# Second layers of sorted blocks with the gelu as stationary side, and their biases from a one-pass product

**Trace summary.** The page is one execution under the profiler, slowest core; times in us unless marked ns, Lnnn a source line. Parts: engine busy times, 40 slices in busy tenths (PEclk is TensorE's granted clock), DMA queues, the critical chain, the costliest instruction groups (busy, mean ns, idle before and its releaser), DMA issues.

```text
span 783.3 us, 18119 instructions
## 1 busy us (share of the span) xinstructions
PE 706.8 (90%) x5542; PEld 427.0 (55%) x5542; DVE 560.8 (72%) x1645; ACT 535.5 (68%) x1654; POOL 425.3 (54%) x474
## 2 busy tenths in 40 slices
PE   5999999999999999998999978569999999999970
PEld 3455655655655556555655545316666556666650
DVE  2576688788788777778788886626778677777760
ACT  1467676576576576676577666229998889998970
POOL 0310100176576575657576677403677767767774
PEclk9999999999999999999999995569999999999995
DMA  9667686566555564544544312396879979979630
GB/s 342 264 247 171 200 215 170 194 209 177 207 191 162 215 227 167 213 156 159 209 176 155 123 31 56 84 217 145 202 192 225 209 192 227 208 188 224 172 88 18
DMA packets 98021, 141.45 MB, mean 181 GB/s; under 512 B 51828, under 2 KB 87797, under 8 KB 93941
## 3 DMA queue, kind: packets, MB, share of 16 engines
q1 hardware_dynamic: 76437, 114.97, 48.6%
q10 hardware_dynamic: 9712, 14.33, 7.9%
q0 software_dynamic: 11776, 11.00, 5.2%
HBM read 123.60 MB, written 18.55 MB: 181 GB/s over the span
## 4 chain that ended last, share of the span: by engine, by line
PE 60%; DVE 17%; DMA 9%; ACT 5%; issue 4%; POOL 2%; SPq 2%; ACTq 0%; POOLq 0%; DVEq 0%
PE psum L476 12%; PE psum L515 6%; PE psum L501 6%; PE psum L612 4%; PE psum L685 4%; PE psum L667 3%; PE psum L697 3%; PE psum L489 3%; DMA out_sorted<-sorted_result,block_rows 3%; PE psum L658 3%; DMA block_pair<-store 3%; POOL out_sorted L1459 2%; PE psum L675 2%; DVE nmax L1207 2%; PE psum L544 2%
## 5 line engine op out<-in xcount | busy, mean ns | idle before, releaser
L1434 POOL DMA_INDIRECT store<-rows_all,row_at x192 | 199.3, 1038 | 61.4 <-issue 59.6
L1459 POOL DMA_INDIRECT out_sorted<-sorted_result,block_rows x176 | 174.1, 989 | 93.8 <-DVE sorted_result L1351 53.0
L476 PE MATMUL psum<-xt,tok_w_sb 128*64 128x392 f32 x768 | 154.1, 511 | 6.7 <-DMA xt<-x_in 6.7
L1446 POOL TENSOR_TENSOR h_store<-hidden_hi,hidden_lo 128x394 f32<-128x394 f32 x32 | 32.8, 1026 | 173.7 <-DVE hidden_lo L1310 129.5
L760 ACT ACTIVATE probs<-psum,nmax 99x197 f32<-99x197 f32 x256 | 107.3, 431 | 9.9 <-DVE nmax L1207 9.8
L870 ACT ACTIVATE pair_gelu<-psum,block_pair 128x128 f32<-128x128 f32 x352 | 98.0, 374 | 18.3 <-PE psum L687 17.0
L1207 DVE TENSOR_REDUCE nmax<-psum 99x2 f32<-99x394 f32 x128 | 69.0, 559 | 30.0 <-PE psum L489 29.6
L501 PEld LDWEIGHTS psum<-mats_sb,probs 99*99 99x99 f32 x512 | 54.1, 173 | 57.0 <-ACT probs L769 35.8
L501 PE MATMUL psum<-mats_sb,probs 99*99 99x99 f32 x512 | 70.2, 272 | 9.1 <-ACT probs L769 8.3
L1327 DVE SCALAR_TENSOR_TENSOR weighted<-psum,b_sb,wb 128x394 f32<-128x394 f32 x64 | 40.2, 628 | 50.9 <-PE psum L667 34.8
L476 PEld LDWEIGHTS psum<-xt,tok_w_sb 128*64 128x64 f32 x768 | 47.9, 137 | 51.7 <-issue 43.3
(11 more groups left out here) (185 smaller groups left out, 1511.2 us busy)
## 6 DMA issues: line engine op xcount, KB each, us to landing
xt<-x_in SPq DMA_DIRECT2D x31, 2352.0 KB, 9.3
block_pair<-store SPq DMA_DIRECT2D x176, 129.5 KB
wb<-w_rows ACTq DMA_DIRECT2D x32, 394.0 KB
block_rows<-store SPq DMA_DIRECT2D x176, 34.0 KB
store<-rows_all,row_at POOLq DMA_INDIRECT x192
out_sorted<-sorted_result,block_rows POOLq DMA_INDIRECT x176
xt<-x_in SPq DMA_DIRECT2D x3, 784.0 KB, 6.4
out_dense<-result ACTq DMA_DIRECT2D x7, 197.0 KB
```

Source lines behind the costliest of these rows:

```text
L476: last = nc.tensor.matmul(tok_bank[D * half:D * half + D, 0:2 * PATCHES], tok_w_sb[:, c, :], xt[p][:, c, half, :], start=(c == 0), stop=(c ...
L1434: nc.gpsimd.indirect_dma_start(sorted_rows, bass.IndirectOffsetOnAxis(row_at[:, u // BATCH, r:r + 1], 0), rows_all[:, u, m, :], None).then ...
L1459: nc.gpsimd.indirect_dma_start(out_sorted, bass.IndirectOffsetOnAxis(block_rows[s][:, ID:ID + 1].bitcast(u32), 0), sorted_result[s][:, :], ...
```

**Old kernel.**

| | before |
|---|---|
| time, median of 3 | 784.71 us |
| the profiled execution | 785.18 us, span 783.3 us |
| granted TensorE clock, mean | 0.95 |
| TensorE busy, 640 to 720 us | 77.85 of 80 us |
| ScalarE busy, 640 to 720 us | 73.47 of 80 us |
| VectorE busy, 640 to 720 us | 59.79 of 80 us |
| GpSimd busy, 640 to 720 us | 57.05 of 80 us |
| DMA engines, mean share, 640 to 720 us | 0.90 |

**Reference program.**

```
w = softmax of the two largest logits, spread over the 8 experts
for e in range(E):                       # E = 8, D = 64, H = 128
    h = gelu(xn @ W1[e] + b1[e])
    y_e = h @ W2[e] + b2[e]
    y = y + y_e * w_full[..., e, None]
```

**Patch.** The second layers of a block take the gelu (128 hidden by 128 tokens) as stationary side and the weights (128 hidden by 64 features) as moving side, so that the result has tokens in partitions. The bias of both experts is written first into the same place of PSUM, by a product of type f32r: its stationary side is a column of the pair's table that has ones in four places, repeated 128 times, its moving side the biases of all experts, split into a high and a low part. The step on ScalarE, the turn back and one round of the pipeline go. Two banks of PSUM alternate for the results.

```diff
@@ the set-up on VectorE (set_up_experts)
-                    dve.wait_ge(expert_weights_loaded, 16 * 5)
+                    dve.wait_ge(expert_weights_loaded, 16 * 6)
+                    nc.vector.tensor_copy(b2_hi[:, :], b2_rows_sb[:, :])
+                    done(nc.vector.memset(b2_parts[:, :].bitcast(f32), 0.0))
+                    nc.vector.tensor_copy(b2_parts[0:2 * E, :], b2_hi[0:2 * E, :].bitcast(f32))
+                    nc.vector.tensor_tensor(b2_parts[BLOCK:BLOCK + 2 * E, :], b2_rows_sb[BLOCK:BLOCK + 2 * E, :],
+                                            b2_hi[BLOCK:BLOCK + 2 * E, :].bitcast(f32), ALU.subtract)
...
@@ TensorE
                 def pair_second_layers(k):
                     pe.wait_ge(pair_gelu_ready, k + 1)
-                    wait(pe, pair_y_ready, k)
+                    wait(pe, sorted_ready, first_block(k - 1))
                     for n, b in enumerate(group(k)):
                         weights = block_pair[b % SLOTS]
+                        to = pair_y_banks[k % 2][:, n, :]
+                        picked = weights[:, 2 * P + 2:2 * P + 3].to_broadcast([P, P]).bitcast(f32r)
+                        nc.tensor.matmul(to, picked, b2_parts[:, :], start=True, stop=False)
                         for h in range(2):
-                            last = nc.tensor.matmul(pair_y_bank[D * h:D * h + D, n, :],
-                                                    weights[:, P + D * h:P + D * h + D],
-                                                    pair_gelu[k % 2][:, n, h, :], start=True, stop=True)
+                            last = nc.tensor.matmul(to[:, D * h:D * h + D], pair_gelu[k % 2][:, n, h, :],
+                                                    weights[:, P + D * h:P + D * h + D], start=False, stop=(h == 1))
                     last.then_inc(pair_y_done, 1)
-
-                def turn_back(k):
-                    pe.wait_ge(pair_y_ready, k + 1)
-                    wait(pe, sorted_ready, first_block(k))
-                    for n, b in enumerate(group(k)):
-                        last = nc.tensor.transpose(back_bank[:, n, :], pair_y[k % 2][:, n, :], identity)
-                    last.then_inc(back_done, 1)
...
-                for r in range(TURNS + SKEW + 4):
+                for r in range(TURNS + SKEW + 3):
...
-                    if 0 <= k - 4 < TURNS:
-                        turn_back(k - 4)
...
@@ ScalarE
-                def take_pair_y(k):
-                    act.wait_ge(pair_y_done, k + 1)
-                    wait(act, back_done, k - 1)
-                    for n, b in enumerate(group(k)):
-                        last = nc.scalar.activation(pair_y[k % 2][:, n, :], pair_y_bank[:, n, :], ACT.Identity,
-                                                    bias=block_pair[b % SLOTS][:, 2 * P + 2:2 * P + 3])
-                    last.then_inc(pair_y_ready, 1)
...
@@ VectorE
                 def add_low(k, n, b):
-                    dve.wait_ge(back_done, k + 1)
+                    dve.wait_ge(pair_y_done, k + 1)
...
-                    nc.vector.scalar_tensor_tensor(with_lo[b % 2][:, :], back_bank[:, n, 0:D], rows[:, W_LO:W_LO + 1],
+                    nc.vector.scalar_tensor_tensor(with_lo[b % 2][:, :], pair_y_banks[k % 2][:, n, 0:D], rows[:, W_LO:W_LO + 1],
...
-                    blocks_of_round(r - SKEW - 4, r - SKEW + 1)
+                    blocks_of_round(r - SKEW - 3, r - SKEW + 1)
...
@@ GpSimd (set_up_pairs)
-                        nc.gpsimd.tensor_copy(pair_bias[0:D, pairs, 2], b2_sb[0:D, i:i + 1].to_broadcast([D, some]))\
-                            .then_inc(pair_bias_ready, 1)
-                        pool.wait_ge(pair_bias_ready, 4 * i + 3)
-                        nc.gpsimd.tensor_copy(pair_bias[D:P, pairs, 2], b2_sb[D:P, i + 1:E]).then_inc(pair_bias_ready, 1)
-                        pool.wait_ge(pair_bias_ready, 4 * i + 4)
+                        pool.wait_ge(pair_bias_ready, 2 * i + 2)
+                    nc.gpsimd.tensor_copy(pair_bias[:, :, 2], bias_rows).then_inc(pair_bias_ready, 1)
...
@@ the arrays
+        np.any(part[:, None, None] == np.stack([low, E + high, 32 + low, 32 + E + high], axis=1)[None, :, :], axis=2),
     ], axis=1)
+    b2_rows = np.zeros((2, 32, 2, D))
+    b2_rows[:, 0:E, 0, :] = a["L0_ffn_b2"]
+    b2_rows[:, E:2 * E, 1, :] = a["L0_ffn_b2"]
+    arrays["b2_rows"] = b2_rows.reshape(64, 2 * D)
```

More of the change, by code:

```diff
@@ L3, with vit_block_program @@
 from contextlib import ExitStack
-def vit_block_program(nc, x, tok_w, columns, wq, wk, w1, b1, wr, br, w2, b2, mats, priority, tables, ranks, pads,
+def vit_block_program(nc, x, tok_w, columns, wq, wk, w1, b1, wr, br, w2, b2, mats, priority, tables, ranks, pads, b2_rows,
                       w_rows, store, block_table, out_sorted, out_dense):
@@ L105, in vit_block_program @@
         b2_sb = sb("b2_sb", [P, E])
+        b2_rows_sb = sb("b2_rows_sb", [D, P])
+        b2_parts = sb("b2_parts", [P, P], f32r)
+        b2_hi = sb("b2_hi", [D, P], f32r)
         pair_bias = sb("pair_bias", [P, PAIRS, 3])
@@ L109, in vit_block_program @@
         eps2 = sb("eps2", [P, 1])
-        widths = (PAIRS, ROWS_BATCH, SORTED_BATCHES * ROWS_BATCH, PIECES * PIECES, PAIRS, 2, SPARSE * PIECES, PAIRS * PAIRS)
+        widths = (PAIRS, ROWS_BATCH, SORTED_BATCHES * ROWS_BATCH, PIECES * PIECES, PAIRS, 2, SPARSE * PIECES, PAIRS * PAIRS,
+                  PAIRS)
         tables_sb = sb("tables_sb", [P, sum(widths)])
         ends = [sum(widths[:k + 1]) for k in range(len(widths))]
-        pair_key, valid, elsewhere, earlier, region, block_number, token_id, up_to = (
+        pair_key, valid, elsewhere, earlier, region, block_number, token_id, up_to, bias_rows = (
             tables_sb[:, e - w:e] for e, w in zip(ends, widths))
@@ L239, in vit_block_program @@
         TABLE_VEC = 15
+        PAIR_BIASES = 2 * (E - 1) + 1
         def stages(t):
@@ L292, in vit_block_program @@
         pair_gelu = [sb(f"pair_gelu{s}", [P, GROUP, 2, P]) for s in range(2)]
-        pair_y = [sb(f"pair_y{s}", [P, GROUP, P]) for s in range(2)]
         with_lo = [sb(f"with_lo{s}", [P, D]) for s in range(2)]
@@ L299, in vit_block_program @@
         y_bank = banks[2]
-        xT_bank, z_lo_bank, z_hi_bank, pair_y_bank, back_bank = (
+        xT_bank, z_lo_bank, z_hi_bank, *pair_y_banks = (
             bank[:, 0:GROUP * P].rearrange("p (g c) -> p g c", c=P) for bank in banks[3:8])
@@ L314, in vit_block_program @@
         pair_z_done, pair_gelu_ready = sem("pair_z_done"), sem("pair_gelu_ready")
-        pair_y_done, pair_y_ready = sem("pair_y_done"), sem("pair_y_ready")
-        back_done = sem("back_done")
+        pair_y_done = sem("pair_y_done")
         with_lo_ready, sorted_ready = sem("with_lo_ready"), sem("sorted_ready")
@@ L342, in _ @@
                 for dst, src in ((prio[:, :, :], priority), (w2_sb[:, :, :], w2), (b2_sb[:, :], b2),
-                                 (tables_sb[:, :], tables), (ranks_sb[:, :, :], ranks)):
+                                 (tables_sb[:, :], tables), (ranks_sb[:, :, :], ranks), (b2_rows_sb[:, :], b2_rows)):
                     sp.dma_start(dst, src).then_inc(expert_weights_loaded, 16)
@@ L365, in _ @@
                         sp.wait_ge(setup_vec, SETUP_ALL)
-                        sp.wait_ge(pair_bias_ready, 4 * (E - 1))
+                        sp.wait_ge(pair_bias_ready, PAIR_BIASES)
                     if 0 <= i < E - 1:
@@ L897, in _ @@
                 act.wait_ge(tok_done, NQ)
-                for r in range(TURNS + SKEW + 4):
+                for r in range(TURNS + SKEW + 3):
                     k = r - SKEW
                     u, e = divmod(r, E)
-                    if 0 <= k - 3 < TURNS:
-                        take_pair_y(k - 3)
                     if 0 <= k < TURNS:
@@ L1341, in add_low, with add_high @@
                 def add_low(k, n, b):
-                    dve.wait_ge(back_done, k + 1)
+                    dve.wait_ge(pair_y_done, k + 1)
                     rows = block_rows[b % SLOTS]
-                    nc.vector.scalar_tensor_tensor(with_lo[b % 2][:, :], back_bank[:, n, 0:D], rows[:, W_LO:W_LO + 1],
+                    nc.vector.scalar_tensor_tensor(with_lo[b % 2][:, :], pair_y_banks[k % 2][:, n, 0:D], rows[:, W_LO:W_LO + 1],
                                                    rows[:, 0:D], ALU.mult, ALU.add).then_inc(with_lo_ready, 1)
-                def add_high(n, b):
+                def add_high(k, n, b):
                     s = b % SLOTS
@@ L1350, in add_high @@
                     wait(dve, block_stored[s], 16 * (b // SLOTS))
-                    nc.vector.scalar_tensor_tensor(sorted_result[s][:, :], back_bank[:, n, D:P],
+                    nc.vector.scalar_tensor_tensor(sorted_result[s][:, :], pair_y_banks[k % 2][:, n, D:P],
                                                    block_rows[s][:, W_HI:W_HI + 1],
@@ L1371, in blocks_of_round @@
                         for b in old:
-                            add_high(n, b)
```

(13 more changed lines are left out.)

**Outcome.** Change in run time: +4.3%.

The change made the kernel slower: 819.72 us (median of 4 runs, 816.46 to 824.07) against 785.55 us for the kernel before on the same chips (784.5 to 788.27), a ratio of 1.0428 with a 95% interval from 1.0395 to 1.046. The profiled executions have spans of 814.7 us after and 783.3 us before, so the two traces can show 31.4 us of it.

What follows compares the result with a forecast made beforehand. It took TensorE to bound the experts' stage: 784.7 us, plus 11 for dearer second layers over 176 blocks, minus 3 for a shorter pipeline, about 792 us. The range was 775 to 808 us, with chance 0.60 for slower.

Steps and rivals of the forecast that it cites:

- What limits the kernel: Experts' stage from about 540 us on: TensorE sets the pace, busy 77.85 of 80 us; work off other engines buys little.
- The direction and its mechanism: Blocks' second layers: passes with 64 moving columns are held up by weight loads, 0.06 to 0.18 us more a block.
- The price of a pass: Second layers and bias: 0.087 us a pass, from passes with 128x99 weights in the stage before; five are 0.44 us.
- the dear end: Five passes in proportion to 128 columns of weights: 0.56 us, 0.18 us more a block, 32 us over 176, 814 us.
- the low end: Five passes at 0.44 us: 0.06 us more a block, 11 us over 176 blocks; the figure taken into the sum.
- The turn back: Turn after the blocks' second layers, removed: 0.42 us for three, 0.14 each, within 0.38 us saved a block.
- The shorter pipeline: End of the kernel: one round fewer leaves 2.75 fewer blocks at GpSimd's pace of 0.96 us, about 3 us less.
- The way to the other side: Loads hide behind products, 0.06 us a pass, a block 0.08 us cheaper; GpSimd then limits, about 770 us; faster: chance 0.26.

**Why the prediction was wrong.**

**The main cause of the outcome.** The new form of the second layers needs five passes for a block, four in float32 and one for the bias, each with a full stationary side of 128x128. Each takes as long as the load of that side, 0.113 us, whether 32, 64 or 128 columns move. TensorE was the engine that set the pace, so a round of the experts' loop (one dense expert and 2.75 blocks) grew from 3.74 to 4.41 us and the kernel from 785.55 to 819.72 us. With the columns that move halved in four of the five passes the kernel took 818.39 us, the same. With the loads of the four halved, in kernels without the fifth, it took 773.53 us and not 802.24; of the 0.79 us that a round with three blocks lost by it, 0.65 are the loads and 0.14 a change of shape that went with them. The width itself is at work, and not only that the side is wider than half of the array: passes with 99 columns to load followed one another every 0.087 us in the kernel before, and with 64, 99 and 128 columns it is 0.88 to 0.91 ns a column.

**What limits the kernel: right.** The prediction said that TensorE sets the pace of this stage and that the relief of ScalarE would buy little. From 640 to 720 us ScalarE is now busy for 50.14 of 80 us, where it was 73.47, TensorE for 80.00, where it was 77.85, and the kernel is slower.

**The direction and its mechanism: right.** It said that passes with only 64 moving columns would be held up by their weight loads. The loads of one block start 0.113 us apart, while 64 moving columns took 0.058 us a pass where the load was as narrow. The Trainium skill, "TensorE: Matmul & The Clock Gate", section "LDWEIGHTS (loading the stationary operand)", states that a load takes P / 1.2 ns with P the number of columns. By that page's figure an estimate is 107 ns for 128 columns and 53 for 64. For these passes the traces agree within a tenth, 0.113 and 0.058 us from load to load.

**The price of a pass: the step that failed.** The prediction priced a pass at 0.087 us, from a pass with 99 columns of weights in the stage before, and put five of them, 0.44 us for a block, into its sum, against 0.38 us for what goes. It had worked out 0.56 us in proportion to 128 columns, and set it aside as the dear end. Measured are 0.57 us. That alone turns its 11 us for 176 blocks into 33. For a cost that grows with the load's width the price of 99 columns was no choice for 128, and the low end had nothing in its favour. The range ended at 808 us, too, below the 814 that the prediction had worked out for its own dear end.

**The turn back was credited in full, and the changes of shape were not priced.** The prediction took off 0.14 us a block, from the 0.42 us of three turns to the next group's start. But the last part of these is the change from a side of 128x128 to sides of 64x128, and this stays: the three turns ahead of it now take 0.48 us to the next start and took 0.38. Besides, the new sides of 128x128 stand between groups with sides of 64x128 and of 128x64, so a round has four changes of shape and had three. With the dense second layer moved ahead of the blocks' second layers, which takes that one change out and leaves all work as it is, the kernel took 810.13 us and a round 0.14 us less. So about 9 us of the loss are the changed order of shapes. "TensorEngine Tiling (Array Packing)" in the Trainium skill, section "Key Properties", states: "Changing tiling mode (not just tile) drains the TensorE". The trace agrees in that time is lost there: the last block before the change holds TensorE for 0.68 us and the others for 0.57, and the round without it is 0.14 us shorter. That the engine drains, these rows can't show.

**The shorter pipeline: near in size, its cause not shown.** The prediction took off 3 us for a round fewer at the end, 2.75 scatters at 0.96 us. The tail behind the last dense first layer fell from 40.9 to 37.4 us. But the scatters there start 1.26 us apart, and 22 of them are left where it was 26. With the bias product left out and half the tokens, in a pipeline as short, 25 are left and the tail takes 40.2 us, so at least a part of the 3.5 us comes from the slower rounds, in which GpSimd falls less behind. That the term came out near is in part luck.

**What else the sum lacked.** The rounds of the kernel before (one dense expert and 2.75 blocks each) included waits of TensorE for blocks whose loads came late, 4.3 us from 530 to 750 us. In the slower rounds they vanish, which gave back about as much. A round without waits grew by 0.77 us, from 3.64 to 4.41: 0.30 by the bias product (4.41 to 4.11 us without it), 0.14 by the change of shape, and the rest of 0.33, as the difference, by the four passes, less the turn back.

**The way to the other side.** It was that loads hide behind the products at 0.06 us for a pass, and that the stage then runs into GpSimd, with about 770 us. That is the price that passes have with 64 columns to load, and with these, and no bias product, the kernel did take 773.53 us. GpSimd's scatters then held the pace back, as that way had it: their 1.26 us each are 3.47 us a round, where TensorE's rounds without waits took 3.37. That is read from the trace, and no run tested it. At 128 columns nothing of it came true.

**What to carry to other kernels.**

Which operand is stationary can decide what a small product costs. Price each pass at the width that its stationary side will have, and don't borrow the price of a narrower one: here 32, 64 or 128 moving columns changed nothing as long as 128 had to be loaded. Swapping the sides to save a transpose gains nothing if the new stationary side is the wide one; a bias that rides along as one more product paid a full load as well, nearly half of the loss. Count also how often the shape of the stationary side changes along TensorE's order, as groups of like shape side by side were worth 9 us here for two moved lines.

**What was not expected of the hardware.**

- One change of the stationary side's shape, from 128x128 to 128x64, cost 0.10 to 0.14 us in TensorE's stream, with all its inputs ready: 0.68 us for the last block where the others took 0.57, and a round 0.14 us shorter without it.
- An f32r product with 128 columns to load and 128 to move took 0.113 us among float32 passes, just what one float32 pass with 64 moving columns took, and whether the two types stood alternately or in groups made no difference (819.72 and 820.63 us).
- With 64 columns to load, though, an f32r product among float32 passes had 0.20 us ahead of it and 0.20 us behind it. Four passes and such a product took 0.58 us, while without it four passes took about 0.23. That f32r products of half width are run in another mode than float32 passes of the same width would account for it, but this was not tested.
- The loads of the turns, with a stationary side of 128x128 as well, were quicker than those of the second layers: one lasts 0.14 us and not 0.19, and three stretch over 0.31 us, 0.085 us apart on average. So the width alone doesn't price every load (weight loads of the kernel after):

```profile
665.99 0.31 PEld L679 LDWEIGHTS psum<-mats_sb,normed 128*128 128x128 f32 x3 [0.61 <-issue]
```
